# Two graph layers on one core: GpSimd copies the row numbers of its own gathers

## The edit

A helper on GpSimd copies four row numbers into `gidx`, signals, and waits for its own signal; it stands after the waits for the ring's places and ahead of the group's four gathers, in all six gathering stages. ScalarE's copies and the waits in front of them are gone.

```diff
@@ -597,18 +597,24 @@
             def offsets(g, c):
                 return bass.IndirectOffsetOnAxis(ap=gidx[:, g, c:c + 1], axis=0)
 
+            def indices(q, chunks, j, g, before=0):
+
+                pool.tensor_copy(gidx[:, g, :], chunks[:, bass.ds(4 * j, 4)]).then_inc(q.idx, 1)
+                pool.wait_ge(q.idx, j + (before + 1))
+
             def wide_by_dst(q):
                 pool.wait_ge(s_hpad, 1)
 
                 def body(i, first):
                     for c in range(TURN):
                         b, g = TURN * i + c, c // 4
-                        if c % 4 == 0:
-                            pool.wait_ge(q.idx, 4 * i + (g + 1))
                         if not first or c > 7:
                             pool.wait_ge(q.mm, b - 7)
                             pool.wait_ge(q.loc, b - 7)
                             pool.wait_ge(q.gv, b - 7)
+                        if c % 4 == 0:
+                            pool.nop(nofuse=True)
+                            indices(q, move[2], 4 * i + g, g)
                         pool.nop(nofuse=True)
                         pool.indirect_dma_start(
                             out=rows[:, c % 8, :, :].rearrange("p k w -> p (k w)"), out_offset=None,
@@ -626,10 +632,11 @@
                     for c in range(TURN):
                         g = c // 4
                         if c % 4 == 0:
-                            pool.wait_ge(q.idx, 4 * i + (g + 1))
                             if not first:
                                 pool.wait_ge(q.mm, 4 * i + (g - 3))
                                 pool.wait_ge(q.loc, 4 * i + (g - 3))
+                                pool.nop(nofuse=True)
+                            indices(q, gb_row[1], 4 * i + g, g)
                         pool.nop(nofuse=True)
                         pool.indirect_dma_start(out=ring1[:, c, :], out_offset=None, in_=gb1,
                                                 in_offset=offsets(g, c % 4)).then_inc(q.got[g], 16)
@@ -643,9 +650,10 @@
                     for c in range(TURN):
                         g = c // 4
                         if c % 4 == 0:
-                            pool.wait_ge(q.idx, 4 * i + (q.q0 + g + 1))
                             if not first:
                                 pool.wait_ge(q.mm, 4 * i + (q.q0 + g - 3))
+                                pool.nop(nofuse=True)
+                            indices(q, gb_row[q.k], 4 * i + g, g, q.q0)
                         pool.nop(nofuse=True)
                         pool.indirect_dma_start(out=ring[:, c, :], out_offset=None, in_=gb,
                                                 in_offset=offsets(g, c % 4)).then_inc(q.got[g], 16)
@@ -982,11 +990,6 @@
             for n in range(STEPS - 7, STEPS):
                 rank(n, n % 6, False, n + 3 >= STEPS)
 
-            def indices(q, j, g):
-
-                rows_of = move[2] if q is wide_d else gb_row[q.k]
-                act.copy(gidx[:, g, :], rows_of[:, bass.ds(4 * j, 4)]).then_inc(q.idx, 1)
-
             def wide_by_dst(q):
                 def place(b, c):
                     act.wait_ge(q.row[c % TURN], b - c % TURN + 16)
@@ -1021,13 +1024,6 @@
                             place(b + 3, c + 3)
                         if not (last and c == TURN - 1):
                             whole(b + 1, c + 1, first and c < 1)
-                        if c % 4 == 3 and not last:
-                            g = c // 4
-                            for e in range(4):
-                                act.wait_ge(q.row[4 * g + e], 16 * i + 16)
-                            indices(q, 4 * i + (4 + g), g)
-                for g in range(4):
-                    indices(q, g, g)
                 for b in range(3):
                     place(b, b)
                 whole(0, 0, True)
@@ -1055,10 +1051,6 @@
                         act.copy(eight(oht_g[:, 4 * g:4 * g + 4, :].rearrange("p e w -> p (e w)")),
                                  ps[:, 2 * (g % 2):2 * (g % 2) + 2, :].rearrange("p b c -> p (b c)").bitcast(BF16),
                                  saturate=False).then_inc(q.oht, 1)
-                        if not last:
-                            indices(q, 4 * i + (4 + g), g)
-                for g in range(4):
-                    indices(q, g, g)
                 for g in range(2):
                     place(0, g)
                 body(0, True)
@@ -1097,13 +1089,8 @@
 
                 def body(i, first, last=False):
                     for g in range(4):
-                        if not last:
-                            act.wait_ge(q.got[g], 64 * i + (q.g0 + 64))
-                            indices(q, 4 * i + (4 + g), g)
                         if not (last and g > 2):
                             whole(4 * i + (q.f0 + g + 1), (g + 1) % 2, q.f0 == 0 and first and g < 1)
-                for g in range(4):
-                    indices(q, g, g)
                 whole(q.f0, 0, q.f0 == 0)
                 body(0, True)
                 with act.Fori(1, NI - 1) as i:
```

## What the kernel has to compute

```python
def _demo_layer(h, src, dst, deg_pos, inv_deg, Wg, Wl, Ws, b):
    g = h @ Wg
    neigh_mean = jax.ops.segment_sum(h[dst], src, num_segments=h.shape[0]) * inv_deg[:, None]
    extra = neigh_mean @ Wl + h @ Ws
    return jax.nn.elu(g + deg_pos[:, None] * extra + b)
...
# second network: sums over both directions of every edge, and over a self-edge per node
seg_sum = jax.ops.segment_sum(src_vec, node_i, num_segments=N)
neighbor_emb = jnp.concatenate([node_feature[node_j], ef, et], axis=1) @ W1.T + b1
neighbors_sum = jax.nn.relu(jax.ops.segment_sum(neighbor_emb, node_i, num_segments=N))
out = jnp.concatenate([neighbors_sum, seg_sum / jnp.maximum(cnt, 1.0)], axis=1) @ W2.T + b2
...
x = _layernorm(x + first(x));  x = _layernorm(x + second(x))
```

## Baseline

| what | value |
| --- | --- |
| median of 3 runs | 11138.12 us (11126.3 to 11338.15) |
| the profiled execution: time, span | 11133.94 us, 11132.1 us |
| busy: TensorE, VectorE, ScalarE, GpSimd | 6914.3, 6415.7, 3572.9, 5183.8 us |
| 3229 to 4419 us (by destination): TensorE, ScalarE, GpSimd busy | 1086.19, 880.18, 516.10 of 1190 us |
| 4440 to 5314 us (by source): TensorE, ScalarE, GpSimd busy | 516.58, 278.72, 552.31 of 874 us |
| ScalarE's copy into `gidx` | 816 times, 192 ns each (median) |
| waits of the gathers by source for that copy | 76.9 us, 26 times |
| gathers of the four summing stages | first at 5870.6 us, last at 10825.1 us |

### One profiled run, no edit

One profiled execution on the slowest core, in us unless ns is written; L12 is line 12 of the kernel. 1 busy time (PEld: TensorE's weight loads), 2 busy tenths in 40 slices (PEclk: granted clock), 3 DMA queues, 4 the chain that ended last, 5 costly groups with the idle time before them and its releaser, 6 DMA issues.

```text
span 11132.1 us, 191621 instructions
## 1 busy us (share of the span) xinstructions
PE 6914.3 (62%) x46640; PEld 6054.1 (54%) x46640; DVE 6415.7 (58%) x15194; ACT 3572.9 (32%) x10119; POOL 5183.8 (47%) x4833
## 2 busy tenths in 40 slices
PE   7899977800039998665465664556635566666656
PEld 6688867800038887454345554455534455445555
DVE  8899972300036665444575555755557555675555
ACT  0233320000027776333491113921129411481111
POOL 0068887866654444666005660056600366206650
PEclk5555555555569999776697777977769877897776
DMA  9965555555569999666396673966629766896670
GB/s 383 387 178 144 144 144 124 122 138 146 141 185 305 306 301 281 167 166 157 104 397 205 192 185 106 394 212 191 186 47 358 267 192 193 260 362 193 192 169 12
DMA packets 1567388, 2320.61 MB, mean 208 GB/s; under 512 B 974516, under 2 KB 1046056, under 8 KB 1567320
## 3 DMA queue, kind: packets, MB, share of 16 engines
q1 hardware_dynamic: 1227608, 1356.73, 36.4%
q0 software_dynamic: 292608, 911.36, 30.0%
q10 hardware_dynamic: 47104, 51.75, 2.0%
HBM read 1328.55 MB, written 986.78 MB: 208 GB/s over the span
## 4 chain that ended last, share of the span: by engine, by line
issue 28%; DVE 20%; PE 19%; another core or an unknown queue 10%; DMA 8%; ACT 7%; DVEq 6%; ACTq 1%; POOL 1%; SPq 0%; POOLq 0%
PE ps L759 6%; PE ps L736 4%; DMA gathered<-ring 3%; DVE mask L1309 3%; ACT ring L1074 3%; DVEq L371 2%; ACT hring L1084 2%; DMA frows<-by_src 2%; DVE node L1500 2%; PE ps L752 2%; DVE oh_s L1368 2%; DVE red L1382 2%; DVE ohj L1227 2%; PE ps L836 2%
## 5 line engine op out<-in xcount | busy, mean ns | idle before, releaser
L650 POOL DMA_INDIRECT ring<-gathered,gidx x2176 | 2154.4, 990 | 3357.0 <-DMA gathered<-ring 2123.5
L580 POOL DMA_INDIRECT by_src<-prow,ppos x1562 | 1957.5, 1253 | 1219.8 <-DMA ppos<-pos 704.0
L1382 DVE TENSOR_REDUCE red<-ps 128x256 f32<-128x768 f32 x680 | 650.0, 956 | 1656.8 <-remote 1219.8
L1462 DVE CAST ring<-ps 128x384 bf16<-128x384 f32 x2176 | 1116.0, 553 | 336.4 <-PE ps L752 291.4
L752 PE MATMUL ps<-hring,oht_g 128*128 128x192 bf16 x8704 | 921.0, 246 | 564.0 <-DVE ring L1462 173.9
L759 PE MATMUL ps<-frows,oh_s 128*128 128x193 f32 x2176 | 670.3, 477 | 896.7 <-issue 545.9
L836 PE MATMUL ps<-ring,oht_g 128*128 128x192 bf16 x8704 | 1068.0, 285 | 172.7 <-issue 115.4
L1074 ACT CAST ring<-ps 128x384 bf16<-128x384 f32 x2176 | 1139.0, 526 | 10.4 <-PE ps L752 10.3
L836 PEld LDWEIGHTS ps<-ring,oht_g 128*128 128x128 bf16 x8704 | 949.1, 126 | 289.5 <-issue 249.7
L752 PEld LDWEIGHTS ps<-hring,oht_g 128*128 128x128 fp8e4 x8704 | 655.3, 97 | 829.7 <-issue 797.1
L759 PEld LDWEIGHTS ps<-frows,oh_s 128*128 128x128 f32 x2176 | 557.7, 283 | 946.2 <-issue 918.2
(11 more groups left out here) (226 smaller groups left out, 12888.1 us busy)
## 6 DMA issues: line engine op xcount, KB each, us to landing
gathered<-ring SPq DMA_DIRECT2D x544, 768.0 KB
by_src<-zeros SPq DMA_DIRECT2D x34, 6272.0 KB, 46.2
frows<-by_src SPq DMA_DIRECT2D x544, 392.0 KB
oht_g<-oht SPq DMA_DIRECT2D x544, 256.0 KB, 6.0
gathered<-got SPq DMA_DIRECT2D x136, 776.0 KB
prow<-in_edge_attr_n SPq DMA_DIRECT2D x284, 352.0 KB
bc<-tidrow ACTq DMA_DIRECT2D x313, 160.0 KB
prow<-in_edge_attr SPq DMA_DIRECT2D x142, 352.0 KB
```

The source lines that it names most:

```text
L580: pool.indirect_dma_start(out=table, out_offset=bass.IndirectOffsetOnAxis(ap=ppos[:, s, j:j + 1], axis=0), in_=prow[:, s, j, :], in_offset ...
L650: pool.indirect_dma_start(out=ring[:, c, :], out_offset=None, in_=gb, in_offset=offsets(g, c % 4)).then_inc(q.got[g], 16)
L1382: return dve.tensor_reduce(red[:, u, :, 0:D], four_of(bank)[:, :, 0:HW].rearrange("p e (a d) -> p e d a", d=D), AX.X, ALU.add)
L1462: dve.tensor_copy(ring[:, c, 2 * HW:4 * HW], ps[:, 2 * (c % 4) + 1, 0:2 * HW]).then_inc(q.gv, 1)
```

## Timing with the edit

The kernel needs nearly the same time, 0.44% more.

The changed kernel takes 11179.78 us (median of 9 runs) where the kernel before takes 11127.98 us (median of 10 runs on the same chip): ratio 1.0044, 95% interval 1.0034 to 1.0055, slower by 51.8 us. The profiled execution of the changed kernel has a span of 11194.6 us. Some executions of every kernel here are disturbed and take 1 to 2% longer; the run with the scratch copy has two undisturbed ones, hence its wide interval.

The account below looks back on a forecast made before the run. TensorE was taken to set the summing stages' 12.2 us period, with GpSimd's copies mostly hidden in its waits. Leaks of perhaps 20 us (summing), up to 10 (by destination) and zero (by source) were summed to about +15: 11150 us, range 11080 to 11250.

Parts of the forecast that it names:

- 20 us in the summing stages: Four summing stages: 272 us of copies added against 479.5 us of GpSimd waits for TensorE; perhaps 20 us leak.
- up to 10 by destination: Wide stage by destination: 68 us of copies hidden in GpSimd's 723 us of idling; up to 10 us leak.
- none by source: Wide stage by source: up to 68 us added, part hidden; 76.9 us of waits for ScalarE's copy go; counted zero.
- The mechanism: Summing stages: TensorE sets the 12.2 us period; two copies, about 1.0 us, fit into GpSimd's 2.26 us wait.
- the price of a copy: GpSimd, ahead of each group of four gathers: copy and its signal estimated at 0.5 us a group.
- The strongest way to slower: VectorE and GpSimd interfere, copy with wait takes 1.8 us: 350 us summing, some 100 by source, 11600 us; slower 0.10.

Follow-up runs that it names:

- the run with the scratch copy: Kernel before, plus in the summing stages a GpSimd copy of the row numbers to an unread tile, with its wait; ratio 1.0125 (0.9999 to 1.0251).

## Review

### Why the prediction was right, and which term was too small

The forecast was 11150 us, in a range of 11080 to 11250 and most likely within 2%; the kernel takes 11179.78 us, 51.8 us more than before. It was right on the outcome, and 30 us low. The rise that it summed up, about 15 us, is itself lower than its own terms (20 us in the summing stages, up to 10 by destination, none by source).

**The mechanism was right, up to the point where the slack ran out.** It said that in the four summing stages, where GpSimd gathers the rows that TensorE sums, GpSimd has slack, that the added work eats it, and that little leaks. Before, GpSimd waited 598.5 us there for TensorE or unnamed releasers (the prediction counted the 479.5 us for TensorE alone); after, 45.5 us. 553 of 604 added us were absorbed. What did not hold is that TensorE goes on setting the period there: its idle time for gathers, ahead of the matmuls that use them, rose from 55.4 to 473.5 us.

**The mis-sized term was the price of a copy: 0.5 us per group of four gathers, 272 us in all.** It measured 1.11 us per group, 604 us, in three parts. The copy itself takes 0.285 us on the mean. The wait for its signal makes the gather behind it start after 0.78 us instead of 0.30, and raises the idle time ahead of gathers from 635.0 to 942.4 us, 0.57 us a group. These two were priced at 0.5 us and cost 0.85. The gathers grew from 990 to 1055 ns on the mean, 0.26 us a group, for which the prediction had no term. The slack was 1.10 us a group, as much as the price; but 45.5 us of waits were left over, so 51.1 us show. That a price of more than double moved the total by no more than 30 us from the forecast is luck: the slack happened to be as large as the true price. The kernel with the copy made twice shows what comes beyond it, 177.5 us for 234.6 us more of work.

**The main cause of the loss: GpSimd, filled to the brim, sets the pace of the four summing stages.** Its time there, busy and idle from each stage's first instruction to its last, rose from 3387.9 to 3439.0 us, 51.1 us, as much as the measured loss of 51.8. With the copies of these stages given back to ScalarE the kernel took 11109.7 us, as long as the one before on that chip (11108.24 us), and GpSimd's time was 3379.9 us. With ScalarE's copies kept and a useless copy with its wait added on GpSimd, it was 3433.1 us, so it does not matter who writes the row numbers.

**Taking away the standstill behind the wait is enough.** With the same copy placed one gather earlier, so that its signal is there when the group begins, the kernel took 11106.17 us, GpSimd's added work fell from 604 to 198 us, and it had 378.5 us of waits for TensorE and unnamed releasers again, though copies (225 ns) and long gathers (1059 ns) were still there. The long gathers alone therefore don't bring the loss; they use up slack.

**The strongest way to slower named the right neighbours and looked only at the copy.** It put the kernel at 11600 us if VectorE and GpSimd got in each other's way and the copy with its wait took 1.8 us. They do meet over the copy, but rarely: the median copy takes 0.19 us, 81 of 544 took over 0.25, each of them beside a VectorE operation with both inputs in SBUF, and copy and standstill together cost 0.85 us. They meet more over the gathers, which account for most of the 0.26 us a group.

**The two wide stages, one pass over the edges by destination and one by source.** By destination up to 10 us of loss were expected, by source none. From the end of the scatters to the end of the last gather by destination it took 1239.9 us before and 1237.1 after: the 49.2 us that GpSimd waited for ScalarE's first copy went, and the length hardly changed. By source, first gather to last, it took 874.6 us before and 864.8 after; but TensorE, which uses the rows, began its last matmul on them 887.2 us after the first gather before (4440.1 to 5327.3 us) and 888.2 us after (4449.2 to 5337.4 us). The gathers end sooner, the stage does not.

### What to carry to other kernels

Before work is put on an engine that issues gathers, count its waits in that stage per unit of work (here: a group of four gathers) and price the whole head of the unit: the instruction, the wait for its signal, and the restart behind that wait, which here cost more than the instruction (0.57 against 0.285 us). If the data are known earlier, issue the small instruction one gather ahead and leave only the wait in place. A price equal to the slack already costs something: here 1.11 us against 1.10 cost 51 us, as 45.5 us of the waits stayed unused.

### What the runs showed of the hardware

**A gather right behind a wait for GpSimd's own copy starts late.** Gathers in a row stand 0.30 us apart; the first one behind the copy's signal started 0.78 or 0.79 us after the copy's end in all 544 groups of the changed kernel's summing stages. With the copy made one gather earlier, so that the wait was over in time, 366 of the 540 gathers behind the wait (each stage's first left out) started within 0.31 us (the others waited longer, for TensorE by the list of waits), and the gather right behind the copy, with no wait between, after 0.16. Where a second copy stood behind the first one's wait, it started after 0.13 us.

**A gather that begins while VectorE runs an operation with both inputs in SBUF is held until that operation ends.** Counted over the summing stages of the changed kernel's trace, 848 of 2176 gathers began under the two one-hot comparisons or the additions of `red` into `node`. All 398 gathers over 1.1 us are among them, and none of the other 1328 took over 1.0 us. Of the 490 that began with more than 0.1 us of the operation left, the median ended 0.82 us after it. The gather of 1.84 us above ended at 7627.85, 0.81 us after the comparison's end at 7627.04. In the kernel before, 1021 began under such an operation, but only 258 took over 1.1 us; why more are long after the change was not tested. The Trainium skill, SBUF — State Buffer, section Who interferes with whom, says that "A DVE instruction with two SBUF inputs contends with a GpSimd instruction that reads SBUF"; the trace agrees, for a gather that reads its row numbers from SBUF. The same section reports a probe in which `tensor_tensor` did not stall DMA; for these indirect gathers the measurement says otherwise.
